# Two matrix products and a layer norm on eight cores: another order for the first tiles, masks in quarters, nine places for x

## The diff under test

It does these things:

- x has nine places instead of eight; tile 8 gets the new one and needs no other tile to be done.
- Tile 0 is loaded in two halves, with a semaphore for the first.
- The loads of W come ahead of those of tiles 6 and 7; the mask of W is applied in 32 parts instead of 8, each counted, and the F products of the first six tiles wait for it chunk by chunk.
- `group_product(0)` moves into these F products, `group_product(1)` behind the Y product of tile 6, `group_product(2)` from chunk 16 of F of tile 9 to chunk 0 of tile 10, the third from chunk 8 to chunk 0 of tile 13, the later ones from chunk 24 to 16.
- VectorE takes the sums of tile 8 ahead of the evacuation of F of tile 0, and those of 9 to 11 in between the next evacuations; the group's second part is split in two.
- ScalarE and GpSimd do their terms of the first tiles (bias, gelu, sums) interleaved, and GpSimd issues the loads of tiles 9 to 14 behind `bias(1)` instead of those of 8 to 13 behind `bias(3)`.

```diff
 EARLY = 6
-XS = 8
+XS = 9
 NQ = 8
 NGR = RC // 4
...
-        xi = E(nc.sbuf_tensor("xi", [128, 2 * D], BF16))
+        xi = E(nc.sbuf_tensor("xi", [128, 3 * D], BF16))
         aux = E(nc.sbuf_tensor("aux", [128, 6 * TS], F32))
...
+            if s == 8:
+                return xi[:, 2 * D:3 * D]
             if s < 2:
...
             for g in range(2, NGR):
-                if (i, c) == ((9, 16) if g == 2 else (13, 8) if g == 3 else (4 * g, 24)):
+                if (i, c) == ((10, 0) if g == 2 else (13, 0) if g == 3 else (4 * g, 16)):
                     return g
...
                     t.wait_ge(sumw_ev, 1)
-                t.wait_ge(x_ld[i % XS], x_count(i))
+                if i == 0:
+                    t.wait_ge(x_half, 16)
+                else:
+                    t.wait_ge(x_ld[i % XS], x_count(i))
                 for c in range(SC):
+                    if i == 0 and c == SC // 2:
+                        t.wait_ge(x_ld[0], 16)
                     if i == 0 and c >= 28:
                         t.wait_ge(a_ev, c + 1)
...
                 y_product(i)
-            group_product(0)
             for c in range(SC):
-                if c % 4 == 0:
-                    t.wait_ge(w_mask, c // 4 + 1)
+                t.wait_ge(w_mask, c + 1)
                 w_sum(c)
                 for i in range(EARLY):
                     if c == 0:
...
                                  WmT32[:, c, :], start=(c == 0), stop=(c == SC - 1))
                     if c == SC - 1:
                         m.then_inc(unit_mm, 1)
-                if c == 24:
-                    group_product(1)
+                if c == 8:
+                    group_product(0)
             for i in range(EARLY, RC):
                 y_product(i)
+                if i == EARLY:
+                    group_product(1)
                 f_product(i)
...
+                if j == 0:
+                    v.wait_ge(x_half, 16)
                 sums(xt(j), S[:, (j % 4) * 128:(j % 4 + 1) * 128], x_sum)
...
                 after()
                 v.tensor_tensor(st(g, VAR), st(g, EX2E), st(g, MSQ),
                                 ALU.subtract).then_inc(var_set, 1)
+
+            def group_scales(g):
+
                 v.wait_ge(sd_set, g + 1)
                 step(v.reciprocal(st(g, RSTD), st(g, SD)))
                 after()
...
             group_first(0)
             statistics(4)
             statistics(5)
-            group_second(0)
+            group_moments(0)
+            group_scales(0)
             statistics(6)
             statistics(7)
             group_first(1)
-            group_second(1)
-            for i in range(EARLY):
+            statistics(8)
+            for i in range(4):
                 f_evacuate(i)
+            group_moments(1)
+            group_scales(1)
+            f_evacuate(4)
+            f_evacuate(5)
+            statistics(9)
             y_evacuate(6)
-            statistics(8)
+            statistics(10)
             f_evacuate(6)
             y_evacuate(7)
-            statistics(9)
+            statistics(11)
             f_evacuate(7)
-            statistics(10)
-            statistics(11)
             group_first(2)
             for i in range(8, RC):
                 j = i + 4
                 if i % 4 == 0:
+
                     if j < RC:
                         squares_sum(j)
-                    group_second(i // 4)
+                    group_moments(i // 4)
                     if j < RC:
                         x_sums(j)
+                    group_scales(i // 4)
+                elif i % 4 == 1:
+                    if j < RC:
+                        squares_sum(j)
+                    y_evacuate(i - 1)
                     y_evacuate(i)
+                    if j < RC:
+                        x_sums(j)
+                    f_evacuate(i - 1)
+                    f_evacuate(i)
                 else:
                     y_evacuate(i)
-                    if i % 4 == 1:
-                        f_evacuate(i - 1)
                     if j < RC:
                         statistics(j)
...
                 if i == 0:
...
                     s.wait_ge(u_op, i - 1)
                 s.activation(two(tb, i), b2B[:, :], AF.Identity,
                              scale=sti(i, SD)).then_inc(prep_b, 1)
-                if i >= EARLY:
-                    prepare_w(i)
             def prepare_w(i):
+
                 if i == 0:
                     s.wait_ge(sumw_ev, 1)
                 if i >= 2:
...
             raw(3)
             square(4)
             raw(4)
+            raw(5)
             square(5)
-            raw(5)
+            root(0)
+            prepare_y(0)
+            prepare_y(1)
             square(6)
-            root(0)
-            prepare(0)
-            prepare(1)
             square(7)
+            square(8)
+            column_sums_w()
             root(1)
-            column_sums_w()
+            gelu(0)
             prepare_w(0)
+            prepare_y(2)
+            gelu(1)
             prepare_w(1)
-            gelu(0)
-            gelu(1)
-            prepare(2)
-            prepare(3)
+            prepare_y(3)
+            gelu(2)
             prepare_w(2)
+            prepare_y(4)
+            gelu(3)
             prepare_w(3)
-            gelu(2)
-            gelu(3)
-            prepare(4)
-            prepare(5)
-            square(8)
+            square(9)
+            prepare_y(5)
+            prepare_y(6)
+            gelu(4)
             prepare_w(4)
+            gelu(5)
             prepare_w(5)
-            gelu(4)
-            gelu(5)
-            prepare(6)
+            square(10)
+            prepare_y(7)
+            prepare_w(6)
             gelu(6)
-            square(9)
-            prepare(7)
+            square(11)
+            prepare_w(7)
             gelu(7)
-            square(10)
-            square(11)
             square(12)
             for i in range(8, RC):
                 if i % 4 == 0:
+                    if i + 5 < RC:
+                        square(i + 5)
                     root(i // 4)
                     prepare(i)
-                    if i + 5 < RC:
-                        square(i + 5)
-                    gelu(i)
                     prepare(i + 1)
                 else:
+                    if i % 4 == 1:
+                        gelu(i - 1)
                     gelu(i)
                     if i % 4 < 3:
...
+                elif 4 <= j < 8:
                     g_.wait_ge(a_mm, 32)
-                elif j >= 2:
+                elif 2 <= j < 4:
                     released(52 + 2 * j)
                     released(53 + 2 * j)
-                g_.dma_start(out=xt(j), in_=x_in[j, :, :]).then_inc(x_ld[j % XS], 16)
+                if j == 0:
+                    g_.dma_start(out=xt(0)[:, 0:2048], in_=x_in[0, :, 0:2048]).then_inc(x_half, 16)
+                    g_.dma_start(out=xt(0)[:, 2048:D], in_=x_in[0, :, 2048:D]).then_inc(x_ld[0], 16)
+                else:
+                    g_.dma_start(out=xt(j), in_=x_in[j, :, :]).then_inc(x_ld[j % XS], 16)
             def w_load(q):
                 if q < 3:
                     g_.wait_ge(a_ev, 32)
                 else:
-                    g_.wait_ge(w_mask, q - 2)
+                    g_.wait_ge(w_mask, 4 * (q - 2))
...
                 g_.wait_ge(W_ld[q % 3], 16 * (q // 3 + 1))
                 g_.wait_ge(fm_ld[q % 3], 16 * (q // 3 + 1))
-                w = WmT[:, q * 2048:(q + 1) * 2048]
-                g_.tensor_tensor(w, w, fms[:, (q % 3) * 2048:(q % 3 + 1) * 2048],
-                                 ALU.mult).then_inc(w_mask, 1)
+                for k in range(4):
+                    w = WmT32[:, 4 * q + k, :]
+                    at = (q % 3) * 2048 + k * 512
+                    g_.tensor_tensor(w, w, fms[:, at:at + 512], ALU.mult).then_inc(w_mask, 1)
             def bias(i):
...
             g_.dma_start(out=perm[:, :], in_=perm_in[:, :]).then_inc(c_ld[2], 16)
-            for j in range(1, XS):
+            for j in range(1, 6):
                 x_load(j)
             w_load(0)
             w_load(1)
...
                 mask(q)
                 if q + 3 < NQ:
                     w_load(q + 3)
-            for i in range(4):
-                bias(i)
-            for j in range(8, 8 + EARLY):
+                if q == 0:
+                    x_load(6)
+                elif q == 2:
+                    x_load(7)
+            x_load(8)
+            bias(0)
+            bias(1)
+            for j in range(XS, XS + EARLY):
                 x_load(j)
             for i in range(4):
                 add_w(i)
                 add_gelu(i)
-            bias(4)
-            bias(5)
+                bias(i + 2)
+            bias(6)
             for i in (4, 5):
                 add_w(i)
                 add_gelu(i)
+            bias(7)
             for i in (6, 7):
-                bias(i)
                 add_w(i)
                 add_gelu(i)
-                x_load(i + 8)
```

(30 more changed lines are left out.)

## The computation

```python
def reference(x, w1, w2, b2, sparse_mask, W, mask):
    xn = (x - mean(x, -1)) / sqrt(var(x, -1) + 1e-5)
    attn = einsum('ds,td->st', w1, w2) * sparse_mask
    y = gelu(einsum('bds,st->bdt', xn, attn) + b2)      # exact gelu
    f = einsum('bsh,oh->bso', xn, W * mask)
    return x + y + f
```

## Where the time went without the edit

| what | before |
|---|---|
| time, median of 3 runs | 1223.31 us (1221.89 to 1223.39) |
| profiled execution, its own time | 1223.58 us |
| its span on the slowest core (all cores 1218.6 to 1222.0) | 1222.0 us |
| TensorE matmuls busy | 1129.3 us (92%) |
| VectorE busy | 760.7 us (62%) |
| ScalarE, GpSimd busy | 442.7 us (36%), 361.7 us (30%) |
| TensorE busy from 420 to 460 us, granted clock there | 6.29 us of 40, 0.62 of full |
| TensorE busy from 460 to 480 us, granted clock there | 19.89 us (84 matmuls) of 20, 0.92 |
| TensorE busy from 560 to 600 us, granted clock there | 35.38 us of 40, 0.91 |
| TensorE busy from 700 to 900 us, granted clock there | 199.05 us of 200, 1.00 |

### Its profile

How to read it: one execution, slowest core, us unless ns; L and a number is a source line. 1 busy time by engine, 2 the same in 40 slices (tenths; PEclk the granted TensorE clock), 3 DMA queues, 4 the chain that set the end, 5 groups by cost and what they waited for, 6 DMA issues and landing times.

```text
span 1222.0 us, 14265 instructions; the slowest of 8 cores (1218.6 to 1222.0 us)
## 1 busy us (share of the span) xinstructions
PE 1129.3 (92%) x5067; PEld 569.6 (47%) x5170; DVE 760.7 (62%) x540; ACT 442.7 (36%) x374; POOL 361.7 (30%) x363
## 2 busy tenths in 40 slices
PE   4779999999699909998999999999999999999998
PEld 1324444445355404554555555555555555555554
DVE  0002222129981577888979797877869797887840
ACT  0000000015324425374544536364554536364531
POOL 2101111120586403151432314041422314151422
PEclk9889999999899959998999999999999999999999
DMA  8999999999854963755738374563728374654100
GB/s 133 183 180 199 186 186 189 181 180 169 204 140 64 178 154 69 156 101 106 147 69 173 72 161 79 129 113 94 147 61 172 70 164 77 139 106 101 43 18 27
DMA packets 45430, 156.47 MB, mean 128 GB/s; under 512 B 5296, under 2 KB 5296, under 8 KB 37168
## 3 DMA queue, kind: packets, MB, share of 16 engines
q0 software_dynamic: 22032, 113.29, 54.4%
q1 hardware_dynamic: 23328, 42.26, 10.7%
HBM read 245.74 MB, written 16.78 MB: 215 GB/s over the span
## 4 chain that ended last, share of the span: by engine, by line
PE 65%; DMA 14%; DVE 12%; issue 4%; POOL 3%; ACT 2%; DVEq 0%; POOLq 0%; ACTq 0%; SPq 0%
PE ps L233 27%; PE ps L226 27%; PE ps L280 10%; DVE S L337 9%; DMA w1r<-w_in 8%; DMA out_t<-aux 3%; DMA xi<-x_in 2%; DMA aux<-xres_in 1%; ACT w1r L483 1%; POOL aux L668 1%; PE ps L306 1%; DVE Tq L363 1%; DVE R L365 1%; POOL yb L655 1%; PE ps L265 0%
## 5 line engine op out<-in xcount | busy, mean ns | idle before, releaser
L337 DVE TENSOR_REDUCE S<-w1r 128x128 f32<-128x4096 f32 x80 | 351.2, 4409 | 2.2 <-ACT w1r L483 2.2
L226 PE MATMUL ps<-Ab,w2T 128*128 128x512 bf16 x1005 | 225.1, 379 | 1.2
L233 PE MATMUL ps<-WmT,w2T 128*128 128x512 bf16 x938 | 210.5, 379 | 0.9
L280 PE MATMUL ps<-w2T,w1r 128*128 128x512 bf16 x815 | 182.0, 381 | 8.2 <-DMA w1r<-w_in 6.7
L226 PEld LDWEIGHTS ps<-Ab,w2T 128*128 128x128 bf16 x1024 | 115.9, 113 | 105.1
L323 DVE TENSOR_TENSOR Ab<-ps,aux 128x512 bf16<-128x512 f32 x32 | 20.1, 684 | 224.8 <-PE ps L280 219.5
L655 POOL TENSOR_TENSOR yb<-yb,tb 128x512 f32<-128x512 f32 x64 | 81.2, 1269 | 262.8 <-ACT tb L508 261.6
L233 PEld LDWEIGHTS ps<-WmT,w2T 128*128 128x128 bf16 x960 | 108.2, 113 | 97.9
L668 POOL TENSOR_TENSOR aux<-aux,yb 128x512 f32<-128x512 f32 x64 | 81.4, 1271 | 238.1 <-ACT yb L526 230.3
L483 ACT ACTIVATE w1r<-w2T 128x4096 f32<-128x4096 bf16 x32 | 115.9, 3623 | 75.0 <-DVE S L337 75.0
L337 DVE TENSOR_REDUCE S<-w2T 128x128 f32<-128x4096 bf16 x32 | 141.2, 4411 | 0.0
(11 more groups left out here) (62 smaller groups left out, 945.7 us busy)
## 6 DMA issues: line engine op xcount, KB each, us to landing
w1r<-w_in POOLq DMA_DIRECT2D x64, 512.0 KB, 23.5
w2T<-x_in POOLq DMA_DIRECT2D x32, 1024.0 KB, 10.8
xi<-x_in POOLq DMA_DIRECT2D x16, 1024.0 KB, 12.0
w1r<-x_in POOLq DMA_DIRECT2D x16, 1024.0 KB, 10.6
aux<-xres_in SPq DMA_DIRECT2D x64, 256.0 KB, 4.0
out_t<-aux SPq DMA_DIRECT2D x64, 256.0 KB, 6.8
aux<-sm_in SPq DMA_DIRECT2D x32, 256.0 KB, 15.7
w2T<-w_in POOLq DMA_DIRECT2D x8, 512.0 KB, 33.1
```

The costliest lines, as they stand in the source:

```text
L226: m = t.matmul(unit_bank(y_unit(i))[:, :], xc(i, c), Ab32[:, c, :], start=(c == 0), stop=(c == SC - 1))
L233: m = t.matmul(unit_bank(f_unit(i))[:, :], xc(i, c), WmT32[:, c, :], start=(c == 0), stop=(c == SC - 1))
L280: i = t.matmul(ps[(b % 2) * 4 + j][:, :], w1s[:, n % 8, dd, j * 128:(j + 1) * 128], w2T32[:, d, :], start=(d == 0), stop=(d == SC - 1))
L337: v.tensor_reduce(dst, src.rearrange("p (h k l) -> p k h l", h=8, l=4), AX.XY, ALU.add).then_inc(read, 1)
```

## Timing with the edit

Faster: a run takes 3.0% less time than it did.

The changed kernel takes 1186.48 us (median of four runs, 1186.05 to 1186.85) against 1223.35 us before; the ratio is 0.9701, 95% interval 0.9684 to 0.9718. By the ratio that is 36.6 us less (3.0%). The profiled execution has a span of 1185.3 us on its slowest core (1181.0 to 1185.3 over the cores). Some executions are slower, with the cores of one or both dies at a lower granted clock; every time and ratio in this document is of executions without that.

The account below looks back on a forecast made before the run. Outside the start TensorE was taken to bound the kernel, except for a few waits between 300 and 600 us. The sum 1223.3 - 38 + 2.4 + 2 gave about 1190 us; predicted 1188 us, between 1174 and 1205.

Parts of the forecast that it names:

- The forecast's own sum: Whole kernel: 1223.3 - 38 + 2.4 + 2, about 1190 us; the likeliest time was put at 1188 us.
- the step which carried it: VectorE's sums in the first tiles: by the new order, group 2 ready at 434 instead of 459 us.
- the forecast's 38 us: Gain at TensorE's new place for group 2, 10 us of work later, reached at about 472 us before.
- VectorE needs about 48: From group 2 to group 3: VectorE needs about 48 us, while group 3 must follow within 41 us.
- a wait of 7 us: TensorE at group 3: a wait of 7 us against 4.6 before, counted as given back, 2.4 in the sum.
- the 41 of the forecast: TensorE from group 2 to group 3: group 3 must follow within 41 us.
- The forecast's 2 us for a lower clock: TensorE: short waits may lower its clock, 2 us given back.
- the chain of waits: Ahead of group 2's last sums (446 us): evacuations hang on a 19.07 us store and an 11.67 us residual load.
- The mask's 9.2 us: TensorE's wait for the first mask of W, 9.2 us, claimed to be contained in the 38 us.
- The wait at tile 6: TensorE waits some 7 us for the evacuation of tile 0, behind the sums of tile 8.
- Shorter masks holding VectorE less: VectorE's small steps: shorter masks hold them less; before, 3.25 us of one beside a mask of 4.10 us.
- The strongest way to the other side: Sums of tiles 9 to 11 wait for ScalarE; group 2 no earlier, groups 3 and 4 late: 1228 us; slower 0.05.

## Review

### Why the prediction was right, and where its sum was not

The forecast was 1188 us, in a range of 1174 to 1205, and 1186.5 was measured. The forecast's own sum gave 1190; it named 1188 without a term for the difference. A ratio below is the time over that of the kernel before, run beside it on the same chip; the change as it stands has 0.9701.

**The main cause.** Before, TensorE stood 33.7 us still for the small product that turns the sums of group 2, since VectorE had the sums of its four tiles only at 459 us. After, VectorE has them at 434.7 us, and TensorE, which reaches its new place at that time, waits 0.36 us. Of this the forecast said 434 us, and that was the step which carried it. The time of the kernel hangs on group 4, the last one that TensorE waits for: it came 36.0 us earlier. Of these, 24.0 us are there at group 2 already. The other 12.0 us came from another part of the change, the reordered loops from tile 8 on, with which VectorE takes 46.1 us from group 2 to group 3 instead of 52.0. With the old loops put back into the changed kernel the ratio was 0.9825: 21 us of the gain stayed, since VectorE, which starts the groups 24 us earlier, has all of them that much earlier. The other 15 us were lost, with TensorE waiting 10.4 and 5.9 us at the next two groups.

**A part of the forecast's 38 us hung on the loops, and it did not say so.** It took the gain at TensorE's new place for group 2, reached at about 472 us before and at 434 us after: 25 us of earlier sums, and 13 us because the place is 10 us of work, done at a slow clock, further on. TensorE did pass this place at 471.3 us before and at 434.9 us after, 36.4 us earlier. But what the place gives does not last by itself: with only the place moved in the kernel before, the ratio was 0.9998, and two waits of 6.8 us stood at groups 3 and 4. A wait moved behind is a wait at the next group as long as VectorE is the slower of the two. What made the room was the new loops, of which the sum had only "VectorE needs about 48" us for the turn to group 3. It took these 48 us as a price (a wait of 7 us); the old turn was 52 us, so they were a gain. The size of the total came out right because 48 was near the new turn, not because the forecast had seen what the loops do. The wait for group 3 was 2.7 us: VectorE took 46.1 us and TensorE 43.4 us instead of the 41 of the forecast. The forecast's 2 us for a lower clock were of the right size: after the 9.9 us wait at tile 6 the next 32 matmuls took 1.4 us longer than at full clock.

**Why the sums of group 2 were late.** The forecast read it from the chain of waits: a store of 19.07 us and a residual load of 11.67 us, made long by loads of x, hold the evacuations that stand ahead of the last sums. One move in the kernel before, the loads of x ahead of two bias additions of GpSimd (issued at 371 instead of 383 us), shortened the residual load to 8.2 us, ended it 10.7 us earlier and gave 8.1 us. Of these 10.7 us, 1.7 are the profiled core's own, 5.8 are shorter transfers (two stores and the residual load), and 3.2 are the time in which GpSimd issued the six loads right ahead of its first additions, which the forecast did not see. So it is shown that the place of these loads makes group 2 late, by 9 us of the 24; only some 6 of them are the running of stores and residual loads against the loads of x. In the changed kernel the loads are out at 360 us; the first store still took 12 us (388.0 to 400.1 us), the second 5 us (400.5 to 405.7 us), and neither stores nor residual loads stand in the chain.

**The mask's 9.2 us are contained in the sum, but not for the reason given.** The forecast counted them as contained, because TensorE would wait 7 us for the evacuation of tile 0 instead. If that were so, the wait for the mask would cost next to nothing in the changed kernel. With the loads of tiles 6 and 7 put back ahead of W in the changed kernel, the mask's wait came back with 8.6 us, the wait at tile 6 shrank by only 1.1 us, and the kernel lost 8.7 us. The step that failed: it treated the start of F as something that only TensorE passes on. GpSimd does its work in order, so the masks also decide when it issues the load of tile 8 (353.9 us, right behind the last mask), and from there run ScalarE's squares, VectorE's sums and all that follows. In that run group 2 came at 440.8 instead of 434.9 us, on a core that was 0.9 us ahead: so about 7 us of the 24 come from here, and this is how the mask's wait is contained in them.

**The wait at tile 6 had about the right size and the wrong reason.** Forecast were 7 us for the evacuation of tile 0; measured were 9.9 us for the column sums of W, which ScalarE copies out behind the squares of tile 8, which waited 15.7 us for that tile. With this copy put ahead of the squares, TensorE waited 9.1 us for the evacuation instead, and the time stayed (ratio 0.9706).

**The ninth place** brings 6 us: with eight places, and the load of tile 8 waiting for F of tile 0, the changed kernel had a ratio of 0.9752. It lets tile 8 be loaded some 6 us earlier, and everything behind passes that on.

**Shorter masks holding VectorE less** did not happen in the way forecast. In the changed kernel this small VectorE step took 4.97 us and ended with a run of four short masks (start, us, instruction):

```profile
309.89 4.97 DVE L385 TENSOR_TENSOR Rr<-R 128x32 f32<-128x32 f32 x1
...
310.30 4.51 POOL L683 TENSOR_TENSOR WmT<-WmT,aux 128x512 bf16<-128x512 bf16 x4
```

Before, steps of 3.25 and 4.47 us ended with one long mask each. In the changed kernel only one step was held for a run, since from 327.7 to 345.0 us GpSimd waited for a load of W and masked nothing. What the quarters give besides, a chunk of W ready sooner for TensorE, was not run by itself.

**The strongest way to the other side** was that the sums of tiles 9 to 11 would hang on ScalarE, chained to GpSimd tile by tile. That chain is there: VectorE stood idle for 16.1 us ahead of the sums of tile 9, until ScalarE had squared that tile (from 397 us on) behind four gelus. But before, VectorE stood 32.4 us for GpSimd in the same stretch and 7.2 us more for the residual load, and group 2 still came 24 us later than in the changed kernel, so the new chain was the shorter one.

**What stays open.** The parts do not add up singly. The place of group 2 gave 0 and the loops 6.4 us in the kernel before, while the loops are worth 15 us in the changed one, where the place is moved. The two need each other: with the new loops in the kernel before, TensorE came to group 3 10.5 us after it was ready, and a later place of group 2 is what would use that. An estimate from the trace of the changed kernel: with the old place TensorE would stand some 10 us for group 2 and, since only 3.2 us of waits for groups follow that could take them up, the kernel would be some 7 us slower; this was not run. Of the 24 us at group 2, moving the loads gave 9 in the kernel before, and in the changed one the order of the loads of W is worth about 7 and the ninth place 5 to 6 (8.7 and 6.2 us of the kernel's time). Two of these act through the load of tile 8, so they need not add. The new order of VectorE's sums and evacuations in tiles 6 to 11, with that of ScalarE and GpSimd, was not run alone, so its share is only what the others leave. Tile 0 in two halves was not run alone either. TensorE starts on that tile at 264.3 instead of 267.9 us, then waits 2.0 us for tile 1, and ends the six Y products at 310.6 instead of 312.0 us.

### What to carry to other kernels

When an engine waits at a point for another, ask first how fast the other one delivers at the following points: if its turn is no shorter than the first engine's work, moving the point gains nothing by itself (ratio 0.9998 here). Bringing the first delivery forward moves all later ones with it (21 us here with the old turn of 52 us), and shortening the turn to 46 us by removing its small waits (5.5 and 1.7 us in each group) gave 15 us on top. An engine that computes and also issues loads passes every delay of its computing on to the loads: put the issue as early in its order as its place in memory allows, and clear of the first stores. The issues themselves take time too: six of them stood 3.2 us in the way of additions that the first store waited for.

### What the runs showed of the hardware that was not expected

VectorE's small steps on SBUF were held beside GpSimd's masks not for one mask but, three times, for a run of them: masks of 1.17 us came four at a time, and steps which take 0.16 to 0.19 us alone took 4.97 us in the changed kernel, and 4.66 and 4.87 us in the one with tiles 6 and 7 loaded first:

```profile
333.13 4.66 DVE L408 TENSOR_SCALAR stt<-stt 128x4 f32<-128x4 f32 x1
...
339.08 4.87 DVE L422 TENSOR_TENSOR stt<-stt 128x4 f32<-128x4 f32 x1
```

The large reductions (4.41 us) kept their time beside the same masks. The Trainium skill, "SBUF — State Buffer", section "Who interferes with whom", has the two engines share a pair of ports as an exclusive lock that one instruction holds to its end, and says that `tensor_reduce` never contends. The trace agrees on the reductions; that the waiting engine did not get in between two short masks is more than the page says. By the trace each of the three steps even began 0.1 to 0.4 us before the first mask of its run, while GpSimd was issuing a load. It is no rule for all work of GpSimd: in the kernel before, beside additions of 1.27 us that followed each other without a gap (359.67 and 360.90 us), a small step of VectorE was held for one of them only (359.91 to 360.97 us). Why masks and additions differ is open.

TensorE's clock fell with its waits: from 440 to 460 us of the kernel before, where it was busy 1.13 us, the granted clock was 0.50 of full speed, that is the lower of its two levels, 1.2 GHz. In the next 20 us it was busy throughout, at 0.92, and did 84 matmuls instead of the 93 of a stretch at full clock. After the wait of 9.9 us in the changed kernel, the 32 matmuls of Y of tile 6 took 8.47 instead of 7.07 us, and behind the wait of 9.1 us that stood at F of tile 6 in another run, 8.81. So these waits of 9 to 34 us cost 1.4 to 2 us beyond themselves.
